# Halved first layer, shorter decay scans, an early start of the next layer's data, and another order in the delta-rule iterations

### Which function is being tuned?

```python
x = x + decay_mixer(_layernorm(x))       # L0_attn_a: rms norm, 4-tap conv, silu, 3 projections,
                                         # chunked decayed sums (chunks of 64), head mix, gate, out projection
x = x + ffn(_layernorm(x))               # silu(x@gate) * (x@up), keep 2 of 4 by size, @down
x = x + delta_mixer(_layernorm(x))       # L0_attn_b: q,k,v,z, 4-tap conv, gated delta rule, norm, out projection
x = x + ffn(_layernorm(x))
```

```python
dt = clip(softplus(dt_raw + dt_bias), 0.001, 2.0)
L = clip(cumsum(-dt, within chunk), -20.0, 0.0)
Ls = L - max(L)
chunk_out = exp(Ls) * cumsum(exp(-Ls) * v_in, within chunk)
bd = L[last of chunk]; bo = chunk_out[last of chunk]
cd = clip(cumsum(bd, over chunks), -80.0, 0.0)
ncd = clip(cd - max(cd), -20.0, 0.0)
carries = cumsum(shifted(bo * exp(-ncd))) * exp(ncd)
final = chunk_out + carries * exp(L)
```

### What was edited?

In the first layer normalising, transposing, scaling, clipping, convolution, activation and the first projection go by halves of the tokens. The decay sum becomes one scan that adds and takes the minimum (a tile `most` holds 20 everywhere but in each chunk's first place, which holds that place's own value), and is positive; the per-chunk ends are multiplied alone, and the carry is added before the product with `fade`. At the layer's end ScalarE and GpSimd split the next layer's first two weight pieces, and the first 4 row tiles are summed, normalised, transposed and split for the feed-forward, which starts with them at hand (`ready=2`, `HAVE=1`). The rooms of both layers are laid out so that these live through. In the delta-rule iterations ScalarE, VectorE, GpSimd and TensorE do the same work in another order: decays, value transposes (now through one bank, `front[1]`), value scaling, the second half's matrices, and the placing of the projections. The diff, cut to its core; the rest counts semaphores to match.

```diff
-            def scaled(b, k):
-                act.wait_ge(s_tr, KD * b + k + 1)
-                if b > 0:
-                    act.wait_ge(s_conv, CONV * (KD * (b - 1) + k + 1))
-                act.activation(xnT[:, k, CONV:], (ps_p if b > 0 else banks[k])[:, :], ACT.Copy,
+            def scaled(h, k):
+                act.wait_ge(s_tr, KD * h + k + 1)
+                act.activation(xnT[:, k, new_tokens(h)], banks[k][:, halves[h]], ACT.Copy,
                                scale=cols[:, 0, k:k + 1]).then_inc(s_sc, 1)
 
-            def first_tap(b, k):
-                n = b * KD + k
-
-                if k < 2:
-                    act.wait_ge(s_clip1, k + 1)
-                else:
-                    act.wait_ge(s_clip, k - 1)
-                act.wait_ge(s_pg, KD * b)
-                act.activation(xc[:, k, :], xnT[:, k, 0:N], ACT.Copy, scale=cols[:, 3, k:k + 1]).then_inc(s_tap, 1)
-
-            def silu(b, k):
-                n = b * KD + k
-                act.wait_ge(s_conv, CONV * (n + 1))
-                act.activation(xc[:, k, :], xc[:, k, :], ACT.Silu, bias=cols[:, 1, k:k + 1]).then_inc(s_xc, 1)
+            def first_tap(h, k):
+                for n in range(h + 1):
+                    if k < 2:
+                        act.wait_ge(s_clip1, 2 * n + k + 1)
+                    else:
+                        act.wait_ge(s_clip, 2 * n + k - 1)
+                act.activation(xc[:, k, halves[h]], xnT[:, k, h * HALF:(h + 1) * HALF], ACT.Copy,
+                               scale=cols[:, 3, k:k + 1]).then_inc(s_tap, 1)
...
             scaled(0, 2)
             first_tap(0, 1)
             scaled(0, 3)
-            silu(0, 0)
             first_tap(0, 2)
             first_tap(0, 3)
+            silu(0, 0)
+            for k in range(KD):
+                scaled(1, k)
+                if k > 0:
+                    silu(0, k)
+            for k in range(KD):
+                first_tap(1, k)
+            for k in range(KD):
+                silu(1, k)
             for b in range(BATCH):
...
+            act.wait_ge(s_next, 16 * lead_up.PIECES)
+            act.wait_ge(s_va, 2 * BATCH * KD)
+            for q in range(lead_up.PIECES):
+                act.copy(lead_up.hi[q], lead_up.raw[q]).then_inc(s_nwh, 1)
+            for k in range(KD):
+                act.wait_ge(s_ntr, k + 1)
+                act.copy(x_hi[:, k, 0:NEXT * P], out_bank(k)).then_inc(s_nhi, 1)
...
+            def row_sums():
+                for i in range(NEXT):
+                    dve.wait_ge(s_res, SUB * (BATCH - 1) + i + 1)
+                    dve.bn_stats(n_stats[:, i, :], x[:, i, :]).then_inc(s_nln, 1)
+                dve.wait_ge(s_nln, NEXT)
+                dve.tensor_tensor(n_sum[:, :], n_stats[:, :, 1], n_stats[:, :, 4], ALU.add).then_inc(s_nln, 1)
+                dve.tensor_tensor(n_gap[:, :], n_stats[:, :, 1], n_stats[:, :, 4], ALU.subtract).then_inc(s_nln, 1)
+                dve.tensor_tensor(n_var[:, :], n_stats[:, :, 2], n_stats[:, :, 5], ALU.add).then_inc(s_nln, 1)
+                dve.wait_ge(s_nln, NEXT + 3)
+                dve.tensor_scalar(n_mean[:, :], n_sum[:, :], 0.5, None, ALU.mult).then_inc(s_nln, 1)
+                dve.scalar_tensor_tensor(n_gap2[:, :], n_gap[:, :], 0.25, n_gap[:, :], ALU.mult, ALU.mult).then_inc(s_nln, 1)
+                dve.tensor_scalar(n_eps[:, :], n_var[:, :], 1.0 / D, LN_EPS, ALU.mult, ALU.add).then_inc(s_nln, 1)
+                dve.wait_ge(s_nln, NEXT + 6)
+                dve.tensor_tensor(n_all[:, :], n_eps[:, :], n_gap2[:, :], ALU.add).then_inc(s_nvar, 1)
+
+            def rows_for_next():
+                dve.wait_ge(s_nrs, 1)
+                for i in range(NEXT):
+                    dve.tensor_scalar(next_rows[:, i, :], x[:, i, :], n_mean[:, i:i + 1], n_rstd[:, i:i + 1],
+                                      ALU.subtract, ALU.mult).then_inc(s_nx, 1)
+
+            def low_for_next():
+                for k in range(KD):
+                    dve.wait_ge(s_nhi, k + 1)
+                    dve.tensor_tensor(x_lo[:, k, 0:NEXT * P], out_bank(k), x_hi[:, k, 0:NEXT * P], ALU.subtract
+                                      ).then_inc(s_nlo, 1)
 
             def add_up(b, tiles):
...
-                dve.tensor_tensor_scan(decs[:, :], within[:, :], dt[:, :], 0.0, ALU.mult, ALU.subtract).then_inc(s_dec, 1)
-                dve.wait_ge(s_dec, 2 * n + 1)
-                dve.tensor_scalar(dec[:, :], decs[:, :], -20.0, 0.0, ALU.max, ALU.min).then_inc(s_dec, 1)
-                dve.wait_ge(s_dec, 2 * n + 2)
-
-                dve.tensor_tensor_scan(cd[:, :], restart[:, :], dec[:, CH - 1:N:CH], 0.0, ALU.mult, ALU.add).then_inc(s_cd, 1)
+                dve.wait_ge(s_most, n + 1)
+                dve.wait_ge(s_exps, 2 * n)
+                dve.tensor_copy(most[:, 0:N:CH], dt[:, 0:N:CH]).then_inc(s_most, 1)
+                dve.wait_ge(s_most, n + 2)
+
+                dve.tensor_tensor_scan(dec[:, :], dt[:, :], most[:, :], 0.0, ALU.add, ALU.min).then_inc(s_dec, 1)
+                dve.wait_ge(s_dec, n + 1)
+
+                dve.tensor_tensor_scan(cd[:, :], restart[:, :], dec[:, CH - 1:N:CH], 0.0, ALU.mult, ALU.subtract
...
-                out = final[:, j % 2, :]
-                dve.tensor_tensor(out, fade[:, :], grow[:, :], ALU.mult).then_inc(s_cum, 1)
+                ends = slice(CH - 1, N, CH)
+                dve.tensor_tensor(seeds[:, :], fade[:, ends], grow[:, ends], ALU.mult).then_inc(s_cum, 1)
...
-                                  fade[:, :].rearrange("p (c t) -> p c t", t=CH),
+                                  grow[:, :].rearrange("p (c t) -> p c t", t=CH),
                                   carry[:, :].rearrange("p (c t) -> p c t", t=1).to_broadcast([P, NCH, CH]),
-                                  ALU.mult).then_inc(s_fin, 1)
+                                  ALU.add).then_inc(s_fin, 1)
+                if n >= 2:
+                    dve.wait_ge(s_pm, n - 1)
                 dve.wait_ge(s_fin, 2 * n + 1)
-                dve.tensor_tensor(out, out, vb[:, :], ALU.add).then_inc(s_fin, 1)
+                dve.tensor_tensor(final[:, j % 2, :], fade[:, :], vb[:, :], ALU.mult).then_inc(s_fin, 1)
                 dve.wait_ge(s_fin, 2 * n + 2)
 
...
-            for part in range(2):
-                statistics(part)
-                variance(part)
-            for part in range(2):
-                normalised(part)
+            statistics(0)
+            variance(0)
+            normalised(0)
+            statistics(1)
+            variance(1)
             dve.wait_ge(s_first, 32)
-            dve.wait_ge(s_set, 4)
+            dve.wait_ge(s_set, 5)
             clip(0, 0)
             clip(0, 1)
+            convolve(0, 0)
+            normalised(1)
+            for k in range(1, KD):
+                convolve(0, k)
+            clip(1, 0)
+            clip(1, 1)
             for k in range(KD):
-                convolve(0, k)
+                convolve(1, k)
             dve.wait_ge(s_tab, 16 * 6)
             dve.tensor_tensor(mix[:, :].rearrange("p (m e) -> p m e", m=16),
...
+            row_sums()
+            add_up(BATCH - 1, range(NEXT, EARLY))
+            rows_for_next()
+            add_up(BATCH - 1, range(EARLY, SUB))
+            low_for_next()
...
-            def project_first(b):
-                for k in range(KD):
-                    pe.wait_ge(s_xc, KD * b + k + 1)
+            def project_first(h, ks):
+                for k in ks:
+                    pe.wait_ge(s_xc, KD * h + k + 1)
                     pe.wait_ge(s_w[k], 16)
                     for group, (bank, done) in enumerate(((ps_dt, s_pdt), (ps_v, s_pv), (ps_g, s_pg))):
-                        for hs in halves:
-                            mm = pe.matmul(bank[:, hs], weights(group, 0, k), xc[:, k, hs],
-                                           start=(k == 0), stop=(k == KD - 1))
-                        if k == KD - 1:
+                        mm = pe.matmul(bank[:, halves[h]], weights(group, 0, k), xc[:, k, halves[h]],
+                                       start=(k == 0), stop=(k == KD - 1))
+                        if h == 1 and k == KD - 1:
                             mm.then_inc(done, 1)
 
-            def transposes(b, k, n):
-                pe.wait_ge(s_vb, 2 * n - 1)
-                pe.wait_ge(s_yn, SUB * (b + 1))
-                pe.wait_ge(s_sc, KD * b + k)
-                for i in range(SUB):
-                    mm = pe.transpose(ps_p[:, i * P:(i + 1) * P], y[:, i, k * P:(k + 1) * P], ident[:, :])
-                mm.then_inc(s_tr, 1)
+            def transposes(h):
+                for k in range(KD):
+                    for i in range(SUB)[halves_of_rows[h]]:
+                        pe.wait_ge(s_yn, i + 1)
+                        mm = pe.transpose(banks[k][:, i * P:(i + 1) * P], y[:, i, k * P:(k + 1) * P], ident[:, :])
+                    mm.then_inc(s_tr, 1)
...
+            for k in range(KD):
+                for i in range(NEXT):
```

(146 more changed lines are left out.)

100 lines of the change are left out of this document (52 added, 48 removed).

### What did one profiled run look like?

The page is one execution under the profiler, slowest core; times in us unless marked ns, Lnnn a source line. Parts: engine busy times, 40 slices in busy tenths (PEclk is TensorE's granted clock), DMA queues, the critical chain, the costliest instruction groups (busy, mean ns, idle before and its releaser), DMA issues. The chain is left out here.

```text
span 1252.8 us, 33841 instructions; the slowest of 8 cores (1241.2 to 1252.8 us)
## 1 busy us (share of the span) xinstructions
PE 1075.9 (86%) x14494; PEld 846.3 (68%) x14494; DVE 844.8 (67%) x1920; ACT 548.2 (44%) x1240; POOL 230.3 (18%) x120
## 2 busy tenths in 40 slices
PE   2999859899999977788888998889898899876796
PEld 1344337688888867777677776777667777654785
DVE  5688666545454565676977778777787787844474
ACT  3443333232321213665646655456554665532432
POOL 3222214121210211000310003101031010121441
PEclk9999979899999987799999999999999999978899
DMA  9600013011120005000000031000310002000620
GB/s 276 216 0 1 0 36 134 34 65 37 34 67 1 1 1 149 2 3 3 20 20 2 4 103 36 3 3 3 102 37 3 3 3 103 3 2 1 237 102 17
DMA packets 21542, 58.49 MB, mean 47 GB/s; under 512 B 2320, under 2 KB 7696, under 8 KB 18320
## 3 DMA queue, kind: packets, MB, share of 16 engines
q1 hardware_dynamic: 21392, 56.33, 13.8%
HBM read 55.80 MB, written 0.52 MB: 45 GB/s over the span
## 5 line engine op out<-in xcount | busy, mean ns | idle before, releaser
L2240 PE MATMUL banks<-x_hi,ups 128*128 128x256 f32 x768 | 180.1, 310 | 6.8 <-PEq L29 4.1
L1833 DVE SCALAR_TENSOR_TENSOR b_conv<-b_raw,b_taps,b_conv 128x256 f32<-128x256 f32 x312 | 146.7, 512 | 38.6 <-ACT b_conv L1516 35.9
L2240 PEld LDWEIGHTS banks<-x_hi,ups 128*128 128x128 f32 x768 | 135.3, 202 | 12.6 <-issue 5.2
L921 DVE TENSOR_TENSOR f_h<-banks,f_silu 128x512 f32<-128x512 f32 (+1 forms) x48 | 28.5, 600 | 135.3 <-PE banks L999 111.4
L999 PE MATMUL banks<-x_hi,ups 128*128 128x512 f32 (+1 forms) x384 | 107.8, 366 | 11.1 <-ACT f_silu L844 6.8
L2240 PE MATMUL banks<-x_lo,ups 128*128 128x256 f32 x384 | 112.8, 294 | 2.1 <-issue 2.1
L999 PEld LDWEIGHTS banks<-x_hi,ups 128*128 128x128 f32 x384 | 71.3, 198 | 23.0 <-ACT f_silu L844 7.6
L2240 PEld LDWEIGHTS banks<-x_lo,ups 128*128 128x128 f32 x384 | 77.6, 202 | 4.3 <-issue 3.2
L1587 ACT COPY b_small_X<-banks 128x128 f32<-128x128 f32 x160 | 38.8, 266 | 90.3 <-PE banks L2331 62.5
L999 PE MATMUL banks<-x_hi,f_w_hi 128*128 128x512 f32 (+1 forms) x192 | 70.3, 366 | 9.0 <-ACT f_silu L844 5.6
L1499 ACT COPY b_raw<-banks 128x512 f32<-128x512 f32 x48 | 28.2, 587 | 102.4 <-PE banks L2240 102.4
(11 more groups left out here) (329 smaller groups left out, 2615.6 us busy)
## 6 DMA issues: line engine op xcount, KB each, us to landing
stage<-in_b_qkvz SPq DMA_DIRECT2D x8, 1024.0 KB, 12.3
stage<-in_ffn_gate SPq DMA_DIRECT2D x6, 1024.0 KB, 5.1
stage<-in_ffn_up SPq DMA_DIRECT2D x6, 1024.0 KB, 7.6
stage<-in_ffn_down SPq DMA_DIRECT2D x6, 1024.0 KB, 5.0
b_w_z<-in_b_qkvz SPq DMA_DIRECT2D x8, 512.0 KB, 5.2
b_o_cur<-in_b_out SPq DMA_DIRECT2D x4, 1024.0 KB, 8.0
a_w_in<-in_a_in SPq DMA_DIRECT2D x4, 768.0 KB, 14.2
a_gate<-in_x SPq DMA_DIRECT2D x2, 1024.0 KB, 8.7
```

The lines of the kernel that those rows point to most:

```text
L921: dve.tensor_tensor(h[:, r, :], up_ps[:, r % 2, 0:TT], silu[:, r % 2, :], ALU.mult).then_inc(s_h, 1)
L1833: dve.scalar_tensor_tensor(conv[:, i, b, :], raw[:, i, b, tap:tap + 2 * P], taps[:, HEADS * (q // PAIRS) + b, i, tap:tap + 1], conv[:, i, ...
L2240: mm = pe.matmul(flat(bank[i % 2])[:, 2 * P * b:2 * P * (b + 1)], wt[:, k, b, i * P:(i + 1) * P], xt[:, k, at:at + 2 * P], start=(k == 0 a ...
```

### How fast was the old version?

| | |
|---|---|
| three runs | 1253.13, 1255.89, 1256.46 us (median 1255.89) |
| profiled execution, its own time | 1254.56 us |
| its span, slowest of 8 cores | 1252.8 us (cores 1241.2 to 1252.8) |
| granted TensorE clock, core means | 0.945 to 0.953 |
| busy: PE, PEld, DVE, ACT, POOL | 86%, 68%, 67%, 44%, 18% |

### What did the forecast say?

TensorE was taken to set the end, so the prediction counted what its idle stretches give back: 5 + 3 + 2 + 11 + 5 = 26 us, from 1255.9 to 1230 us, range 1217 to 1244 us.

### Did it help?

Change in run time: +3.0%.

The changed kernel takes 1297.24 us (median of 4 runs, 1281.53 to 1345.19) against 1254.96 us, the median of 4 runs of the kernel before. The ratio is 1.0296, 95% interval 1.0203 to 1.0389: slower by 3%, where 1230 us had been forecast. The ratio leaves out the run of 1345.19 us, a slow one, in which the four cores of one die had a mean granted clock of 0.82 to 0.84; the median of the other three is 1295.68 us. The page of the profiled execution (1295.68 us): its span, the busy times, and the granted clock in 40 slices; and behind it the clock of before.

A forecast was written before the change was run, and what follows sets the result against it.

The forecast's parts named there:

- The iterations: Delta-rule iterations: reordering their beginning serves the join's predecessors on VectorE sooner; 5 us of gain, plus or minus 8.
- The prediction's other side: Each of 16 iterations: first level's product precedes the join, later value transposes delay 2 us; 32 us lost, 1267 us; slower 0.04.
- The border: First layer's end to the feed-forward: only transposes, a copy, a subtraction and the block change remain; start about 174, 11 us gained.
- The start: First layer's start: halves of the tokens overlap normalising, transposing, convolution and projection; 5 us gained of TensorE's 8.9 us wait.
- The scans and the output product: First layer: TensorE's waits for copied values, 5.0 us, shrink by 3 us; the similar wait ahead of the output product by about 2.

### Why was the prediction wrong?

It had four terms, 5 us at the start, 5 us in the scans and ahead of the output product, 11 us at the border and 5 us in the delta-rule iterations, and summed them to 1230 us. 1297 us was measured. In short: the main cause is the new order in the delta-rule mixer, whose iterations took 592.5 us in place of 563.6, and the first layer gave at most about half of its 21 us. "The iterations" are here the 15 spans between the beginnings of the mixer's 16, median of the 8 cores; "clock lost" is the length of stretches below full clock times the missing share.

**The iterations: the failed step.** The prediction said that nothing is removed there, that the new order "gives the join's predecessors on VectorE to what is needed sooner", and took 5 us of gain. They lost 29 us (563.6 to 592.5). The changed mixer alone in the kernel before gave 592.7 us, the old mixer in the changed kernel 562.0, so the cause lies in the mixer's order. The slowest core after beside the slowest before: its mixer begins 13.4 us later (491.4 against 478.0) and its iterations take 26.0 us more (591.6 against 565.6), which is 39.4 of the 41.1 us by which the span grew (1252.8 to 1293.9). In the kernel before with the changed mixer, ScalarE's second value scaling put behind the convolution's first tap gave 19.7 us back; with VectorE's second half of the matrices put ahead of the scaling of the solved rows (`to_the_end`) too, another 14.2 came back, and at 558.8 us the loss was gone. Main cause: two moves that each put work in front of what a short chain needs.
- The value transposes moved behind TensorE's levels, and ScalarE scales them ahead of the tap. ScalarE goes in its written order: its waits for these transposes rose from 20.9 to 41.2 us, 1.19 us of them at once in one iteration, with the tap behind. VectorE's convolutions waited for the tap (34.4 us became 64.1), and the join of the third level stood behind them: TensorE's wait there rose from 0.2 to 13.5 us, and was 0 with the scaling behind the tap. Late scaling alone, with the transposes where they had been, left the iterations at 564.2 us on the six cores at full clock.
- VectorE did half of the matrices, then waited for the solve (8.2 us of waits in all, 1.4 with the order put back), then did the other half, so the join came later than needed. TensorE's two waits ahead of the state update and of the first level, 28.3 us in all before, became one place with 30; with the order put back they were 21.5.

**The clock was left out.** The prediction's other side named much of this: the first level's product arrives earlier than the join, and the later value transposes delay the chain. Its price was 2 us an iteration, 32 us, near the 29 measured, but it had 4 chances in 100, and that the size fits is in part luck: it counted waits alone. TensorE's idle time rose by some 17 us; with the waits the granted clock went from 2.4 to 1.2 GHz, mostly for 3.4 or 6.8 us at a time, 14 to 17 times a core in place of 4 to 8, and clock lost rose from 12.8 to 35.0 us. The two overlap, so they sum to more than the 29 us. Counted over the 8 cores, a stretch at half clock began during a TensorE wait or within 3.4 us behind it for 8 of 208 waits of 0.5 to 1.5 us, 25 of 40 of 2.2 to 2.5 us, and all 55 that were longer. Waits of 1.5 us or more that began at full clock were 77 before and 136 after. The Trainium skill, "TensorE: Matmul & The Clock Gate", Part 1, says that the gate sets the rate by how busy the engine has been recently; by that rule, the trace agrees.

**The moved `log_decays`** (VectorE's second block of log decays, put ahead of the last join and the state) looked like the plainest fault, with three waits of 3.7 us for the state on a core. Put back, with TensorE's product of it, it gave nothing (595.1 against 592.7 us), and the fastest of the mixers still had it moved. A visible wait was not the cost.

**The border: near, on the best cores.** 11 us were forecast. From the last row addition to the feed-forward's first product it took 17.2 us before and 6.5 to 9.8 us after, a gain of 7.5 to 10.8 us on the six cores at full clock. Not foreseen was the wait of 4.7 to 8.1 us for the identity matrix that this layer loads for itself at its start: what had been hidden under the layer norm now stands on the path.

**The start: mis-sized.** 5 us were forecast. On core 5 the first projection starts at 25.42 in place of 32.15, but with one eighth of the work at first and a wait of 7.54 us ahead of it, and the first scan's argument comes at 49.34 in place of 51.63: 2.3 us. That is the best core: on the six it is from 1.8 us later to 2.3 us earlier, and the three on which 10.2 us at half clock began at 20 to 22 us gained nothing (0.1 us at most).

**The scans and the output product: wrong, near 0 or less.** The waits for the copied values were to shrink from 5.0 us by 3; one of 4.0 us remained. GpSimd's weight split now runs beside the last scan, where two VectorE products of 16 columns took 4.31 and 4.42 us (a like one before: 0.18), and TensorE waited 3.83 us for the result; on four cores a stretch of 10.2 us at half clock followed. From the first scan's argument to the last row addition the time went from 0.9 us less to 4.4 us more. The Trainium skill, "GPSIMD Engine Reference", section 1, says that GpSimd shares its SBUF interfaces with VectorE and contends with instructions that have two SBUF inputs; both slow products have two, so the trace agrees. Together the first layer and the border brought the mixer forward by 1.6 to 11.1 us on the six cores at full clock, of 21 forecast, and the changed kernel with the old mixer took 0.9867 of the time of the kernel before.

**Two cores at a clock of 0.81.** In the profiled run cores 2 and 3 ran the first layer at 0.81 from about 38 to 195 us, but for some 5 us, and ended it 23 to 24 us later than before, which set the slowest core; in the run of 1281.53 us no core stood out so. The Trainium skill, "TensorE: Matmul & The Clock Gate", Part 1, says that a peak-current limiter takes a whole die to 13/16 once three of its cores run dense matmuls. The rate agrees with 0.81, the extent does not: here two cores of a die had it and the other two not. Whether the changed first layer makes it likelier stays open: the one traced run of the kernel before in that session had none of it (its 4 runs took 1253 to 1256 us), while in a later session the unchanged first layer had it on all 8 cores.

### What carries over to other kernels?

When work is only reordered, follow each moved piece on every in-order engine to the one behind it: what waits for late data must not stand ahead of what feeds a short chain. Price a wait of TensorE by its length plus what the clock loses with it. Several short waits cost less clock than one long one: 8 of 208 waits of 0.5 to 1.5 us had a stretch at half clock behind them, and all of those over 2.5 us. Where GpSimd work is moved off the path, look at what VectorE does meanwhile.

### What did the runs show of the hardware?

- In the changed kernel, 25 of 40 TensorE waits of 2.2 to 2.5 us were followed by a stretch at half clock, mostly of 3.4 us. Of 24 waits of 3.7 us for the state, 23 had one of 6.8 us, which began before the wait was over. Before, waits of 2.2 to 3.1 us did so too (42 of 60), and none was longer.
- Some VectorE products of two SBUF operands slow down many times beside GpSimd tensor operations: 4.31 and 4.42 us for 16 columns, where a like one took 0.18 with GpSimd idle, and one `g_lo` of 512 columns took 2.83 us beside a weight split, where the one before it, with GpSimd idle, took 0.67 us. The delay is not even: `g_hi` beside the same split took 0.69 us.
- The granted clock of 0.81 came in pairs of cores (0 and 1, 2 and 3, and so on), mostly for 120 to 160 us at a time, and the pairs of one die differed.
